# Later x, diagonals by partition, state 6 through ScalarE, and an earlier pair of out_proj tiles

**Trace summary.** One profiled execution on the slowest core, in us unless ns is written; L12 is line 12 of the kernel. 1 busy time (PEld: TensorE's weight loads), 2 busy tenths in 40 slices (PEclk: granted clock), 3 DMA queues, 4 the chain that ended last, 5 costly groups with the idle time before them and its releaser, 6 DMA issues. The chain is left out here.

```text
span 2207.5 us, 33017 instructions; the slowest of 8 cores (2167.2 to 2207.5 us)
## 1 busy us (share of the span) xinstructions
PE 2011.4 (91%) x10966; PEld 1449.6 (66%) x10966; DVE 1860.0 (84%) x2019; ACT 1576.4 (71%) x2961; POOL 1726.4 (78%) x1014
## 2 busy tenths in 40 slices
PE   2789999999899988999999999999999999989999
PEld 1356676666566665667666666666666667758787
DVE  4688988899799998899889999999999999932464
ACT  1488777888787877787778887888788777623462
POOL 1079878888888897889899898889888989833472
PEclk9888889999999999999999999999999999878999
DMA  9040006100610052003310141015100710150001
GB/s 281 23 106 1 1 12 167 49 15 2 172 39 29 1 126 87 29 1 75 119 49 1 33 160 35 15 22 172 34 15 10 222 35 14 35 180 1 1 1 39
DMA packets 88870, 132.98 MB, mean 60 GB/s; under 512 B 24092, under 2 KB 46236, under 8 KB 88316
## 3 DMA queue, kind: packets, MB, share of 16 engines
q1 hardware_dynamic: 85532, 124.58, 19.9%
q10 hardware_dynamic: 3168, 6.29, 1.0%
HBM read 118.46 MB, written 12.39 MB: 59 GB/s over the span
## 5 line engine op out<-in xcount | busy, mean ns | idle before, releaser
L893 POOL TENSOR_TENSOR hs<-hs,c_rows 128x1024 f32<-128x1024 f32 x512 | 1115.7, 2186 | 55.5 <-DVE hs L852 54.3
L852 DVE TENSOR_TENSOR_SCAN hs<-bank,carry,hs 128x512 f32<-128x512 f32 x576 | 710.0, 1263 | 17.9 <-ACT bank L587 12.7
L1105 PEld LDWEIGHTS bank<-identity,hs 128*128 128x128 f32 x4096 | 492.3, 143 | 223.4 <-issue 210.2
L852 DVE TENSOR_TENSOR_SCAN hs<-da,carry,bank 128x512 f32<-128x512 f32 x448 | 565.2, 1271 | 70.0 <-ACT da L587 34.1
L884 POOL TENSOR_TENSOR hs<-du,b_rows 128x512 f32<-128x512 f32 x340 | 434.8, 1279 | 174.3 <-issue 93.5
L1105 PE MATMUL bank<-identity,hs 128*128 128x128 f32 x4096 | 559.4, 277 | 2.6 <-POOL hs L893 2.6
L587 ACT ACTIVATE bank<-delta,neg_a 128x512 f32<-128x512 f32 x576 | 390.5, 683 | 189.9 <-DVE hs L852 144.1
L939 PE MATMUL bank<-b_diag,du_t 128*128 128x128 f32 x2560 | 355.5, 283 | 41.3 <-DVE hs L852 40.1
L587 ACT ACTIVATE da<-delta,neg_a 128x512 f32<-128x512 f32 x448 | 319.8, 714 | 65.9 <-DVE hs L852 64.5
L939 PEld LDWEIGHTS bank<-b_diag,du_t 128*128 128x128 f32 x2560 | 321.0, 197 | 59.1 <-DVE hs L852 31.6
L974 PE MATMUL bank<-xn,w_in_x 128*128 128x512 f32 x512 | 267.3, 615 | 24.2 <-DVE xs L768 15.5
(11 more groups left out here) (217 smaller groups left out, 2395.9 us busy)
## 6 DMA issues: line engine op xcount, KB each, us to landing
c_rows<-b_and_c_rows SPq DMA_DIRECT2D x64, 512.0 KB, 11.7
b_rows<-b_and_c_rows SPq DMA_DIRECT2D x72, 256.0 KB, 11.4
w_out<-in_out_proj SPq DMA_DIRECT2D x30, 512.0 KB, 3.8
b_diag<-b_diagonals SPq DMA_DIRECT2D x35, 256.0 KB, 7.9
x<-x SPq DMA_DIRECT2D x8, 1024.0 KB, 11.7
xres<-in_x SPq DMA_DIRECT2D x28, 256.0 KB, 7.0
x<-xres SPq DMA_DIRECT2D x28, 256.0 KB, 2.4
xn<-in_x ACTq DMA_DIRECT2D x6, 1024.0 KB, 17.5
```

What stands on the lines that cost most here:

```text
L852: dve.tensor_tensor_scan(state(step), decay, inflow, carry[:, STATE * j + n:STATE * j + n + 1], ALU.mult, ALU.add).then_inc(h_ready, 1)
L893: pool.tensor_tensor(hs[:, two, 0:T], hs[:, two, 1:], c_rows[:, n - 1:n + 1, :], ALU.mult).then_inc(hc_ready, 2)
L1105: mm = pe.matmul(y_ps[:, q * P:(q + 1) * P], weighted(STATE * (JT * c + js) + ns)[:, q * P:(q + 1) * P], identity[:, :], start=ns == 0 and ...
```

**Timings so far.**

| | us |
|---|---|
| median time of the kernel before | 2192.81 |
| the profiled execution: its time | 2209.21 |
| its span (first to last instruction of the slowest core) | 2207.5 |
| spans of its eight cores | 2167.2 to 2207.5 |
| TensorE busy | 2011.4 (91%) |
| VectorE busy | 1860.0 (84%) |
| GpSimd busy | 1726.4 (78%) |
| ScalarE busy | 1576.4 (71%) |

**Computes.**

```python
xn = layernorm(group_norm(x)) * ln_w + ln_b         # per token, over 512 channels
xin, z = split(xn @ in_proj_w.T)
xs = silu(causal_conv4(xin) + conv_b)
dt, B, C = split(xs @ x_proj_w.T)                   # 32, 16, 16
delta = softplus(dt @ dt_proj_w.T + dt_proj_b)
# for every token t, channel d, state n:
h[t, d, n] = exp(delta[t, d] * A[d, n]) * h[t-1, d, n] + delta[t, d] * xs[t, d] * B[t, n]
y[t, d] = sum_n h[t, d, n] * C[t, n] + xs[t, d] * D_skip[d]
x2 = x + (y * silu(z)) @ out_proj_w.T
```

**Patch.** The load of x for the coming chunk is issued at slot 3 of the chunk before it, nine slots later than before (slot 122 of the one before that), and the norm's steps move later by 6 to 8 slots; in_proj's slots stay. The diagonals in DRAM are laid out by partition, so that one partition's four blocks (2 KB) are read in one run instead of four of 512 B. State 6 goes from the diagonal way to the ScalarE way, which leaves four diagonal states. In out_proj a few products move by one to five slots; after the last chunk, the six products of its last two output tiles move from slots 3 to 6 to slots 0 to 3, ahead of the last sums of the states in the same slots.

```diff
-BY_SCALAR = (10, 13)
+BY_SCALAR = (6, 10, 13)
...
-X_LOAD = STEPS - 6
-NORM, MEAN, CENTER = (4, 5, 7, 8), (6, 7, 8, 9), 11
-SQUARE, VARIANCE = (12, 14), (13, 14, 15, 17)
-RSTD, NEWTON, SCALE, AFFINE = 20, 23, 24, 26
+X_LOAD = 3
+NORM, MEAN, CENTER = (11, 12, 14, 15), (13, 14, 15, 16), 19
+SQUARE, VARIANCE = (20, 21), (21, 22, 23, 24)
+RSTD, NEWTON, SCALE, AFFINE = 26, 29, 30, 32
...
-OUT_MM = ((None, None, None, None, None, None, None, 13), (17, 17, 18, 18, 20, 20, 21, 23),
-          (29, 30, 31, 31, 32, 34, 35, 37), (43, 44, 45, 46, 48, 49, 51, 52))
-OUT_ADD = (17, 27, 41, 56)
+OUT_MM = ((None, None, None, None, None, None, None, 12), (17, 17, 18, 19, 20, 25, 26, 27),
+          (30, 31, 32, 33, 34, 35, 36, 37), (43, 44, 45, 46, 48, 49, 51, 52))
+OUT_ADD = (16, 29, 41, 56)
...
-LAST_REST = ((2, (3, 4, 4)), (3, (5, 5, 6)))
+LAST_REST = ((2, (0, 1, 1)), (3, (2, 3, 3)))
...
-    diag_d = nc.dram_tensor("b_diagonals", [N_G, BLOCKS, P * P], FP32).ap()
+    diag_flat = nc.dram_tensor("b_diagonals", [N_G, P * (T + 1)], FP32).ap()
+    diag_d = diag_flat[:, 0:P * T].rearrange("w (p t) -> w p t", t=T)
+    diag_places = diag_flat.rearrange("w (p r) -> w p r", r=T + 1)[:, :, 0:T:P].rearrange("w p q -> w q p")
...
-                            sp.dma_start(diag_d[w:w + 1, :, 0:P * P:P + 1],
+                            sp.dma_start(diag_places[w:w + 1, :, :],
                                          bc_rows[n:n + 1, :].rearrange("a (q p) -> a q p", p=P),
...
-                                sp.dma_start(b_diag[:, w, :, :], diag_d[w].rearrange("q (p c) -> p q c", p=P)
+                                sp.dma_start(b_diag[:, w, :, :].rearrange("p q c -> p (q c)"), diag_d[w]
                                              ).then_inc(diag_loaded[w], 16)
...
-                            g = f + 1
-
-                            if 1 < g < CHUNKS and slot == X_LOAD:
-                                wait(act, z_mm, JT * (g - 1))
+                            if front and f > 1 and slot == X_LOAD:
+                                act.wait_ge(z_mm, JT * (f - 1))
                                 settle(act, act_fence)
-                                act.dma_start(xn[:, g % 2, :, :], x_v[g // CB, g % CB]).then_inc(x_loaded, 16)
+                                act.dma_start(xn[:, f % 2, :, :], x_v[f // CB, f % CB]).then_inc(x_loaded, 16)
```

More of the change, by code:

```diff
@@ L338, in setup_sync @@
                     sp.wait_ge(diag_blank, 1)
-                    sp.dma_start(diag_d.rearrange("w q (p c) -> p (w q) c", p=P),
-                                 b_diag[:, :, :, :].rearrange("p w q c -> p (w q) c")).then_inc(diag_zeroed, 16)
+                    sp.dma_start(diag_d.rearrange("w p t -> p w t"),
+                                 b_diag[:, :, :, :].rearrange("p w q c -> p w (q c)")).then_inc(diag_zeroed, 16)
                     for ct in range(2):
```

**Effect.** Change in run time: +1.4%.

The changed kernel takes 2221.9 us (median of 4, 2214.41 to 2235.13) against 2191.02 us for the kernel before: a ratio of 1.0145, interval 1.0099 to 1.019. It is slower by about 30 us, outside the range that was forecast.

What follows compares the result with a forecast made beforehand. VectorE's scans were taken to bound mid-chunk, TensorE behind a border, with both starving at it. The terms -18 - 6 - 10 + 12 = -22 us, trimmed to -17, gave 2176 us, range 2138 to 2206.

Steps and rivals of the forecast that it cites:

- TensorE saves 31 us with state 6, of which 10 come back: Over 64 tiles, turning state 6 saves TensorE 31 us; TensorE bounds a third of each chunk, so about 10 return.
- The scaling behind softplus costs 12 us: Scaling falls two slots behind softplus, where VectorE already waits 34.1 us for ScalarE's decays; charged 12 us.
- The wait for x, 18.7 us on the slowest core, mostly goes, and 6 us of clock with it: At chunk borders, most of ScalarE's 18.7 us wait returns, plus some 6 us from clock and refilling.
- The norm's later steps cost nothing: No term in the sum; only the opposing case had the norm, closer to in_proj, make TensorE wait.
- the sentence on the other side: ScalarE's added work before the scan and TensorE waiting at the norm cost some 50 us against 25 gained: 2218 us.
- The end of layer 0 moves by 2 us at most: At the end of layer 0, a shift of at most 2 us either way, counted as nothing.

**Why the prediction was wrong.**

The main cause of the measured outcome is the place where ScalarE scales state 6. With state 6 alone given to ScalarE the kernel was 19 us slower (ratio 1.0085, 1.006 to 1.0111); with the same scaling issued four slots earlier, ahead of softplus, it was as fast as before (0.9995, 0.9953 to 1.0037), with the same 81 us of added ScalarE work and the same state gone from TensorE's diagonals. Within the whole change the early issue took 2221.9 us to 2198.8 us, most of the loss of about 30. The rest, 7 to 19 us, stays with the change when state 6 is left out of it (2195.0 and 2206.6 us against 2188).

Point by point:

- *TensorE saves 31 us with state 6, of which 10 come back.* The saving was sized about right: with the early scaling TensorE has 28 us less of this work on core 0. But even then it only paid for the work added on ScalarE: VectorE's waits for y, which TensorE turns back for it, fell from 31.5 to 20.8 us on core 0, its waits for decays rose from 32.8 to 50.2 us, and the time stayed where it was.
- *The scaling behind softplus costs 12 us, through VectorE's waits for decays.* This step failed. The place was named, but not the waiter, and the size was too small: 19 us alone, 23 us within the change. In the whole change these waits stayed at 32.9 us on core 0. (The waits for the decays of the broadcast states rose there from 11.8 to 33.1 us; with state 6 alone they were 11.3 us and with x and the norm alone 40.3, so they belong to the norm.) TensorE, which takes its work in order, waited instead: for scaled tiles 78.5 us in 66 waits, where the same core waited 7.0 us before. At 700 us one sees the chain: softplus and its two table loads hold ScalarE for 3.3 us, two decays go first, the scaling ends at 703.58 us, TensorE has been idle for 2.15 us, and its next pair of products takes 1.91 us instead of 1.02 at the lower clock. VectorE pays further on. In the whole change it is the wait for y: on core 4 it was 39.1 us with the late scaling and 22.6 with the early one. With state 6 alone the wait that grew most is the one ahead of the norm's Newton steps, 15.0 us instead of 4.6. The Trainium skill, page "ScalarE: Activation LUTs", section "What ACT_TABLE_LOAD costs", puts a load at about 1283 ns; the rows agree, 1.28 us. The same section of the Trainium skill adds about 1.38 us of drain to every switch of set; here the load starts 0.02 us after the activation ahead of it has ended, and the next activation 0.02 us after the load, so no such drain shows. The Trainium skill's "TensorE: Matmul & The Clock Gate", section "What's actually happening", says that the clock is throttled by default and that activity releases it; the pair of 1.91 us behind an idle stretch agrees, though behind an equal wait at 937 us the pair took 1.02.
- *The wait for x, 18.7 us on the slowest core, mostly goes, and 6 us of clock with it.* This step failed too. The 18.7 us were one core's: on cores 0, 1, 4 and 5 the wait was 10.2 to 19.3 us before and 3.1 to 10.6 us after, 9 us less in the mean, half of what was charged. How much of this is the later issue's doing stays open: on the same cores the wait was 11.4 to 22.5 us with x and the norm of the changed kernel put back, but only 3.8 to 9.9 us with x at its old slots and state 6 alone moved, and still 8.9 to 13.0 us with x and the norm alone moved. The clock gave nothing back: core 0's mean granted clock fell from 0.983 to 0.973. The issue moved nine slots later and the norm only seven, so the distance shrank from ten slots to eight, 14.5 us, where a load took 13.6 to 17.4 us to land on core 0.
- *The norm's later steps cost nothing.* They had no term in the sum and stood only in the sentence on the other side, and this failed as well. With x and the norm later and nothing else, the kernel took 2215.5 us, about 27 us more than before. ScalarE's third and fourth square wait up to 3.65 us for TensorE to free one of two buffers, and VectorE waits 4.37 us for the decay behind them; on core 4 a chunk takes 232 to 233 us where it took 225.4 before. With the out_proj slots that come with it this shrinks: the change without state 6 took 2195.0 and 2206.6 us.
- *The end of layer 0 moves by 2 us at most.* Right: from the skip's product of the last tile to layer 1's first product, 27.4 us before and 27.2 us after on core 0.

The sentence on the other side named both places and had the sign, and its 2218 us came near the measured 2221.9. But both of its waiters were others: the scaling held up TensorE, where it saw VectorE's scan, and the norm's squares held up ScalarE, where it saw TensorE wait ahead of in_proj. So the near number is in part luck. The weighing failed: a gain was counted at a full 24 us from waits of one core, and a cost at 12 us from the wrong engine's waits.

**What to carry to other kernels.**

When work moves to another engine, look first at where in that engine's order it lands, and at who waits for it there: here a state moved from TensorE to ScalarE cost 19 us with its scaling behind softplus and nothing with it in the last slot of the tile before. Count a saving on one busy engine against the work it puts on another: 28 us less on TensorE and 81 us more on ScalarE cancelled. Read a wait on several cores before charging it: the wait for x was 10.2 us on one core and 19.3 on another. When a load is issued later, set the distance to its first use against the landing times in the trace, and check that everything behind that use still finds its buffers free.

**What the runs showed of the hardware.**

A short wait of TensorE in mid-chunk can be followed by products at the lower clock level: behind the 2.15 us in the rows shown a pair takes 1.91 us instead of 1.02, and the granted clock of the 25 us around falls to 0.93. Such a wait then costs more than its own length. It is not so each time: on core 0 of the changed kernel the same wait of 2.15 us comes once a chunk, at 470, 704, 937, 1174, 1407 and 1639 us, and slow products follow within 3 us at 470, 704 and 1174, while at 937, 1407 and 1639 the next pair takes 1.02 us.

Diagonals read as one run of 2 KB instead of four of 512 B, with one state less to load, landed in 4.5 us instead of 7.9 by the pages' medians. This is not shown to be the layout's doing: in the old layout the median is 6.9 us with x and the norm alone moved and 5.8 us with state 6 alone moved, and in the new layout with all five states it is 6.7. No wait of the compute engines for a diagonal's transfer stands among the waits of core 0, before or after.
